# Batch statistics in attention, small bf16 counting products, expert tables in the mix stage, silu and gate through tanh

**Profile.** The page is one execution under the profiler, slowest core; times in us unless marked ns, Lnnn a source line. Parts: engine busy times, 40 slices in busy tenths (PEclk is TensorE's granted clock), DMA queues, the critical chain, the costliest instruction groups (busy, mean ns, idle before and its releaser), DMA issues. The chain is left out here.

```text
span 1664.3 us, 31273 instructions
## 1 busy us (share of the span) xinstructions
PE 1219.9 (73%) x7174; PEld 850.1 (51%) x7175; DVE 1199.9 (72%) x2442; ACT 698.4 (42%) x2002; POOL 727.8 (44%) x694
## 2 busy tenths in 40 slices
PE   0034465987887888756778722999999999999565
PEld 0034453565655556533445411777777777777122
DVE  7989923787886778765868632777777777777487
ACT  3344413776776777751222100333333333333233
POOL 7466622222221222001756634666666666666000
PEclk9997567999999999777988865999999999999788
DMA  3000038656566465411010102777778767776796
GB/s 94 0 1 0 0 96 147 121 103 120 92 127 104 94 124 90 77 37 38 26 19 19 20 7 81 261 260 261 259 254 265 267 218 247 243 256 215 302 388 231
DMA packets 81136, 231.47 MB, mean 139 GB/s; under 512 B 19280, under 2 KB 20177, under 8 KB 78738
## 3 DMA queue, kind: packets, MB, share of 16 engines
q1 hardware_dynamic: 50642, 152.55, 35.5%
q0 software_dynamic: 30400, 77.84, 13.7%
HBM read 245.68 MB, written 67.73 MB: 188 GB/s over the span
## 5 line engine op out<-in xcount | busy, mean ns | idle before, releaser
L1433 PE MATMUL d_pG<-d_W,d_XT 128*128 x1280 | 305.4, 382 | 0.2 <-issue 0.2
L558 ACT ACTIVATE b_E<-b_pS,b_negmax 128x256 f32<-128x256 f32 x512 | 235.7, 474 | 138.0 <-DVE b_negmax L491 137.4
L1433 PEld LDWEIGHTS d_pG<-d_W,d_XT 128*128 128x128 f32 x1280 | 232.3, 192 | 26.0 <-issue 0.8
L491 DVE TENSOR_REDUCE b_negmax<-b_pS 128x2 f32<-128x512 f32 x256 | 172.5, 674 | 98.9 <-PE b_pS L627 98.5
L1301 POOL DMA_INDIRECT d_X<-h,d_sourcec x168 | 163.2, 971 | 96.6 <-issue 70.4
L1310 POOL DMA_INDIRECT choices<-d_Y,d_destc x160 | 162.6, 1016 | 85.0 <-issue 73.3
L312 PE MATMUL a_ps<-a_G,a_U 128*64 128x32 f32 x1024 | 57.9, 294 | 160.7 <-DVE a_U L244 127.7
L452 POOL TENSOR_TENSOR b_mul<-b_mul 128x256 f32<-128x256 f32 x32 | 23.2, 725 | 330.5 <-DVE b_mul L487 330.5
L1447 PE MATMUL d_pY<-d_W,d_interT 128*128 x320 | 164.6, 596 | 3.0 <-DVE d_Y L1269 2.4
L858 POOL DMA_INDIRECT lists<-c_entryc,c_pos x128 | 125.0, 977 | 85.1 <-issue 48.4
L1259 DVE RECIPROCAL d_inter<-d_inter 128x128 f32<-128x128 f32 x160 | 152.4, 953 | 5.5
(11 more groups left out here) (258 smaller groups left out, 2390.2 us busy)
## 6 DMA issues: line engine op xcount, KB each, us to landing
d_W<-in_w_experts SPq DMA_DIRECT2D x160, 768.0 KB
b_qk<-qk_parts SPq DMA_DIRECT2D x256, 128.0 KB, 4.8
e_G<-choices SPq DMA_DIRECT2D x16, 2048.0 KB, 10.3
qk_parts<-b_split SPq DMA_DIRECT2D x32, 512.0 KB, 3.1
h<-y SPq DMA_DIRECT2D x16, 256.0 KB
out<-e_o SPq DMA_DIRECT2D x16, 256.0 KB, 9.6
d_X<-h,d_sourcec POOLq DMA_INDIRECT x168, 3.5
choices<-d_Y,d_destc POOLq DMA_INDIRECT x160, 4.4
```

Of the source, the lines that this page charges most:

```text
L491: V_.tensor_reduce(negmax[:, j % 2, g], pS[:, j % 2, g], AX.X, ALU.max, negate=True).then_inc(s_max, 1)
L558: ins = A_.activation(E[:, j % 2, g, s], pS[:, j % 2, g, s], ACT.Exp, bias=negmax[:, j % 2, g, s:s + 1], accum_out=sums[:, j % 2, g, s:s + 1])
L1433: ins = T_.matmul(pG[:, u % 2, 0:2 * INTER], XT[:, u % 2, j * P:(j + 1) * P], W[:, bass.ds(at, 1), j * 2 * INTER:(j + 1) * 2 * INTER].rear ...
```

**Starting point.**

| what | before |
| --- | --- |
| median of 3 runs | 1653.71 us (1652.5 to 1659.41) |
| the profiled execution: its time, its span | 1667.77 us, 1664.3 us |
| TensorE, VectorE, ScalarE, GpSimd busy in the span | 73%, 72%, 42%, 44% |
| attention, 225 to 742 us: TensorE, VectorE busy of 517 us | 414.92, 361.12 us |
| 742 to 766 us, attention's end to the first output product: TensorE, VectorE busy of 24 us | 3.32, 16.73 us |
| mix loop and tables, 766 to 1020 us: TensorE, VectorE, GpSimd busy of 254 us | 163.97, 157.54, 135.42 us |
| mix stage's shared expert: reciprocal, one tile | 964 ns |
| one of the two counting products of a tile (128 x 64, bf16) | 0.21 us |
| VectorE's waits for list scatters to land, 766 to 990 us | 29.2 us in 7 waits |

**Reference program.**

```python
# attention, after the two softmaxes
y = out.transpose(0, 2, 1, 3).reshape(b, e, s)
yg = y.reshape(b, H, e // H * s)
mean = jnp.mean(yg, axis=-1, keepdims=True)
var = jnp.var(yg, axis=-1, keepdims=True)
yn = ((yg - mean) * jax.lax.rsqrt(var + 1e-05)).reshape(b, e, s)
yn = yn * gamma[None, :, None] + beta[None, :, None]
y = (yn * (1.0 - INIT_LAMBDA)).reshape(b, s, e)
return y @ wo.T
# experts
logits = x @ gate_w.T
topv, topi = jax.lax.top_k(logits, TOP_K)
rw = jax.nn.softmax(topv, axis=-1)
gu = jnp.einsum('nh,eih->nei', x, gu_w)
gate, up = (gu[..., :I], gu[..., I:])
inter = jax.nn.silu(gate) * up
out = jnp.einsum('nei,ehi->nh', inter * W[:, :, None], dp_w)
sh_inter = jax.nn.silu(x @ sh_gate_w.T) * (x @ sh_up_w.T)
out = out + jax.nn.sigmoid(x @ sh_gate1_w.T) * (sh_inter @ sh_down_w.T)
```

**Patch.**

- Attention: after each tile of `y`, VectorE takes its statistics (`bn_stats`), and one slot later their aggregate, into `tok_mv`. The mix stage starts with the group product.
- Entry table of the mix stage: one instruction for sixteen.
- Counting: `onehot` is bf16; TensorE adds up its 8 slices in each of the two counting products (16 small products a tile), and the reduction to `chosen` is gone.
- Expert tables: `place_experts` holds what stood at the start of the expert stage's VectorE stream; it runs in the mix stage, ahead of the last step. In the expert stage the loads of expert weights wait for the three copied table rows alone, and no more for the lists.
- silu and the gate: `0.5 * (1 + tanh(x / 2))` for `1 / (1 + exp(-x))`, so an exponential, an addition, a reciprocal and two products become a tanh and two fused instructions.

```diff
@@ attention_phase, VectorE, after a tile of y
+                        dve.wait_ge(s_y, n + 2)
+                        dve.sem_inc(passed_v, 1)
+                        V_.bn_stats(bna[:], y[:, bass.ds(n, 1)].rearrange("p o n -> p (o n)")).then_inc(s_bn, 1)
+                    done = half_done(c, par, j, LAG + 1)
+                    if done:
+                        n = done[2]
+                        dve.wait_ge(s_bn, n + 1)
+                        dve.sem_inc(passed_v, 1)
+                        V_.bn_aggr(mva[:], bna[:]).then_inc(s_mv, 1)
+                        dve.wait_ge(s_mv, n * 2 + 1)
+                        V_.tensor_copy(tok_mv[:, bass.ds(n, 1)].rearrange("p o a -> p (o a)"), mva[:]).then_inc(s_mv, 1)
@@ mix_phase, VectorE, ahead of the tiles
-                for t in range(TILES):
-                    do(st, V_.tensor_scalar(entry[:, t * TOPK:(t + 1) * TOPK], cst("choice"), float(P * TOPK * t), None, ALU.add), False)
-
-                for t in range(TILES):
-                    do(st, V_.bn_stats(bna[:, t], y[:, t]), False)
-                st.wait(dve)
-                dve.sem_inc(passed, 1)
-                for t in range(TILES):
-                    do(st, V_.bn_aggr(tok_mv[:, t], bna[:, t]), False)
-                assert st.n == TOKEN_STATS
-                st.wait(dve)
+                do(st, V_.scalar_tensor_tensor(entry[:].rearrange("p (t k) -> p t k", k=TOPK), bc(cst("count")[:, 0:TILES], 2, TOPK),
+                                               float(P * TOPK), bc(cst("choice"), 1, TILES), ALU.mult, ALU.add), False)
@@ mix_phase, VectorE, each tile
-                        do(q, V_.tensor_tensor(onehot[:], bc(cst("experts"), 1, TOPK), bc(topf[:], 2, EXPERTS), ALU.is_equal))
                         with nc.allow_low_precision(reason="zeros and ones"):
-                            do(q, V_.tensor_reduce(chosen[:], onehot[:].rearrange("p k e -> p e k"), AX.X, ALU.add), False)
+                            do(q, V_.tensor_tensor(onehot[:], bc(cst("experts"), 1, TOPK), bc(topf[:], 2, EXPERTS), ALU.is_equal), False)
...
-                        do(q, V_.tensor_scalar(rc[:, par], ex[:], 1.0, None, ALU.add))
-                        do(q, V_.reciprocal(rc[:, par], rc[:, par]))
+                        do(q, V_.tensor_scalar(rc[:, par], ex[:, INTER:INTER + 1], 0.5, 0.5, ALU.mult, ALU.add), False)
...
-                        do(q, V_.tensor_tensor(inter[:], rc[:, par, 0:INTER], pR[:, GATE:GATE1], ALU.mult))
-                        do(q, V_.tensor_tensor(inter[:], inter[:], pR[:, UP:GATE], ALU.mult), False)
+                        do(q, V_.scalar_tensor_tensor(inter[:], ex[:, 0:INTER], 1.0, pR[:, GATE:GATE1], ALU.add, ALU.mult))
+                        do(q, V_.scalar_tensor_tensor(inter[:], inter[:], 0.5, pR[:, UP:GATE], ALU.mult, ALU.mult), False)
...
+                    if isinstance(base, int) and c == LAST - 1:
+                        dve.wait_ge(s_rk, TILES * RK)
+                        place_experts(dve, V_, keep, where, consts)
@@ mix_phase, ScalarE and TensorE
-                        A_.activation(ex[:], pR[:, GATE:JOINT], ACT.Exp, scale=-1.0).then_inc(s_ex, 1)
+                        A_.activation(ex[:], pR[:, GATE:JOINT], ACT.Tanh, scale=0.5).then_inc(s_ex, 1)
...
-                        T_.matmul(pC[:, 0:EXPERTS], beforeb[:], chosen[:], start=True, stop=True)
-                        T_.matmul(pC[:, EXPERTS:2 * EXPERTS], onesb[:], chosen[:], start=True, stop=True).then_inc(counted, 1)
+                        for i, which in enumerate((beforeb, onesb)):
+                            for k in range(TOPK):
+                                ins = T_.matmul(pC[:, i * EXPERTS:(i + 1) * EXPERTS], which[:], onehot[:, k],
+                                                start=(i == 0 and k == 0), stop=(k == TOPK - 1), skip_group_check=True)
+                        ins.then_inc(counted, 1)
@@ expert_phase, VectorE (the instructions of place_experts, unchanged, left its start)
                 dve.wait_ge(turned, 1)
                 for i, bank in enumerate(table_banks):
-                    do(V_.tensor_copy(tab[:, i], bank), False)
+                    do(V_.tensor_copy(tab[:, i], bank), i == 2)
+                V_.tensor_copy(new[:, 0:1], new[:, 1:2]).then_inc(tabled, 1)
...
-                    V_.tensor_scalar(inter[:, w], ex[:], 1.0, None, ALU.add).then_inc(s_r, 1)
-                    dve.wait_ge(s_r, t * 3 + 1)
-                    V_.reciprocal(inter[:, w], inter[:, w]).then_inc(s_r, 1)
-                    dve.wait_ge(s_r, t * 3 + 2)
-                    V_.tensor_tensor(inter[:, w], inter[:, w], pG[:, w, 0:INTER], ALU.mult).then_inc(s_r, 1)
-                    dve.wait_ge(s_r, t * 3 + 3)
-                    V_.tensor_tensor(inter[:, w], inter[:, w], pG[:, w, INTER:2 * INTER], ALU.mult).then_inc(s_in, 1)
+                    V_.scalar_tensor_tensor(inter[:, w], ex[:], 1.0, pG[:, w, 0:INTER], ALU.add, ALU.mult).then_inc(s_r, 1)
+                    dve.wait_ge(s_r, t + 1)
+                    V_.scalar_tensor_tensor(inter[:, w], inter[:, w], 0.5, pG[:, w, INTER:2 * INTER], ALU.mult, ALU.mult).then_inc(s_in, 1)
@@ expert_phase, the other engines
-                pool.wait_ge(st_s, ROWS)
-                sp.wait_ge(ready, 1)
+                sp.wait_ge(tabled, 1)
-                    A_.activation(ex[:], pG[:, u % 2, 0:INTER], ACT.Exp, scale=-1.0).then_inc(s_ex, 1)
+                    A_.activation(ex[:], pG[:, u % 2, 0:INTER], ACT.Tanh, scale=0.5).then_inc(s_ex, 1)
-                pe.wait_ge(st_s, ROWS)
```

More of the change, by code:

```diff
@@ L323, with attention_phase @@
 INIT_LAMBDA = 0.8
-def attention_phase(nc, hT, y, wq, wq_loaded, w_qkv, rope_in, parts, lambdas, consts):
+def attention_phase(nc, hT, y, tok_mv, wq, wq_loaded, w_qkv, rope_in, parts, lambdas, consts):
     with ExitStack() as ctx:
@@ L346, in attention_phase @@
         maskb, identb = sb("maskb", [P, 2, P], BF16), sb("identb", [P, P], BF16)
+        bna, mva = sb("bna", [P, 6]), sb("mva", [P, 2])
         lam = sb("lam", [P, 4, HD])
@@ L361, in attention_phase @@
         s_scores, s_max, s_exp, s_small, s_d = (sem(n) for n in ("scores", "max", "exp", "small", "mixed"))
+        s_bn, s_mv, passed_v = sem("y_stats"), sem("y_mean_var"), sem("passed_dve")
         s_t, s_dt, s_pv, s_ot, s_back, s_y = (sem(n) for n in ("mixed_t", "mixed_t_evac", "pv", "pv_evac", "pv_back", "y"))
@@ L368, in walk @@
         def walk(engine, slot):
-            for j in range(LAG):
+            for j in range(PEEL):
                 slot(0, 0, j)
             with engine.Fori(0, BATCH // 2 - 1) as i:
-                for j in range(LAG, HEAD_PAIRS):
+                for j in range(PEEL, HEAD_PAIRS):
                     slot(i * 2, 0, j)
@@ L377, in walk @@
                     slot(i * 2 + 1, 1, j)
-                for j in range(LAG):
+                for j in range(PEEL):
                     slot(i * 2 + 2, 0, j)
-            for j in range(LAG, HEAD_PAIRS):
+            for j in range(PEEL, HEAD_PAIRS):
                 slot(BATCH - 2, 0, j)
-            for j in range(HEAD_PAIRS + LAG):
+            for j in range(HEAD_PAIRS + PEEL):
                 slot(BATCH - 1, 1, j)
@@ L699, in qk_columns @@
     return order.reshape(-1)
-LAG_T, LAG_PV, LAG, HEAD_PAIRS = 3, 4, 6, HEADS
+LAG_T, LAG_PV, LAG, PEEL, HEAD_PAIRS = 3, 4, 6, 7, HEADS
 QUAD, HALF = 4, HEADS // 2
@@ L729, with mix_phase @@
 SPARE = 128
-def mix_phase(nc, hT, y, keep, d, consts):
+def mix_phase(nc, hT, y, tok_mv, keep, where, d, consts):
     with ExitStack() as ctx:
@@ L746, in mix_phase @@
         gb = sb("gb", [P, 2, 2, 2])
-        bna = sb("bna", [P, TILES, 6])
-        tok_mv = sb("tok_mv", [P, TILES, 2])
         gmean, diff, gvar, grstd = (sb(n, [P, TILES]) for n in ("gmean", "diff", "gvar", "grstd"))
@@ L760, in mix_phase @@
         negtop, wsum = sb("negtop", [P, 1]), sb("wsum", [P, 2])
-        onehot, picked = sb("onehot", [P, TOPK, EXPERTS]), sb("picked", [P, TOPK, EXPERTS])
-        chosen = sb("chosen", [P, EXPERTS], BF16)
+        onehot, picked = sb("onehot", [P, TOPK, EXPERTS], BF16), sb("picked", [P, TOPK, EXPERTS])
         R = sb("R", [P, EXPERTS])
@@ L766, in mix_phase @@
         entryc = sb("entryc", [P, 2, TOPK], I32)
-        ex, rc, inter = sb("ex", [P, INTER + 1]), sb("rc", [P, 2, INTER + 1]), sb("inter", [P, INTER])
+        ex, rc, inter = sb("ex", [P, INTER + 1]), sb("rc", [P, 2, 1]), sb("inter", [P, INTER])
         interT = sb("interT", [P, INTER])
@@ L779, in mix_phase @@
         s_z, s_ln, s_rt, s_si, s_rk = (sem("dve_" + n) for n in ("z", "norm", "route", "silu", "rank"))
-        Z, LN, RT, SI, RK = 2, 4, 6, 4, 7
+        Z, LN, RT, SI, RK = 2, 4, 5, 3, 7
         z_turned, z_taken, hs_taken, joined = sem("z_turned"), sem("z_taken"), sem("hs_taken"), sem("wo")
@@ L878, in _ @@
                 do(st, V_.memset(carry, 0.0), False)
-                for t in range(TILES):
```

(101 more changed lines are left out.)

**Forecast.** It placed the gain at two seams where one engine works in series, with GpSimd's scatters filling mix tiles and TensorE the expert loop: -10.5 - 5.8 + 4 - 2 - 1 = -15.3 us, so 1638 us, range 1625 to 1651.

**After the run.** Change in run time: -1.6%.

The changed kernel takes 1623.67 us (median of 4 runs, 1621.63 to 1630.21) for 1653.11 us of the kernel before (4 runs): a ratio of 0.9838, 95% interval 0.9811 to 0.9865, so 26.8 us less (22 to 31). The two medians alone differ by 29.4 us; the text goes by the ratios, which come with an interval. 15.3 us were forecast.

The account below looks back on a forecast made before the run.

Parts of the forecast that it names:

- the stretch ahead of the first output product: Between attention's end and the first output product: moving the row statistics into attention takes 10.5 us off, if weight loads have landed.
- the tables: Seam to the experts: the tables, which ran alone before the list reads, move under the last list scatters, 5.8 us off.
- the statistics in attention: Attention: sixteen times 0.60 + 0.15 + 0.16 us of moved VectorE work is 15 us, of which 4 us lengthen the path.
- the earlier weight loads: Start of the expert stage: weight loads start earlier, but the first tile then waits for its gathered rows; nothing added.
- the shorter silu in the expert loop: Expert loop: TensorE is busy 510 of 525 us, so the silu only shortens fill and drain, 1 us off.
- over 2 us per tile less of VectorE in the mix loop: Mix loop: VectorE loses reduction, reciprocal and one pass, but GpSimd's scatters fill most of a tile; 2 us off in all.
- the sixteen small products: Mix loop, TensorE nearly full: sixteen small products for two, an estimated 1 to 1.5 us.

**Why the forecast had the direction right and the size too small.**

The main cause of the measured 26.8 us is the work of one engine that stood alone between stages and was moved under other work. The statistics are the larger part: taken alone on the kernel before, with the one-instruction entry table, they made it 13.1 us faster (10 to 16), and in the traces the stretch from the last tile of `y` to the first output product fell from 23.4 to 13.0 us. Undoing tables, weight loads and expert silu together cost 11.9 us, with some 5 us of uncertainty, of which the traces place 10.2. The mix loop's counting and silu are worth the rest, 1.8 us, with some 4 us of uncertainty: two kernels that differ in nothing else took 0.9921 and 0.9910 of the kernel before. For these three parts the forecast had 6.5, 6.8 and 2 us, so both misses go the same way and none hid another. The median of 1623.67 us lies 1.3 us below its range of 1625 to 1651 us; the measured ratio times the median that it started from, 1653.71 us, is 1626.9 us, just inside.

- The forecast took 10.5 us off the stretch ahead of the first output product. Traces: 10.6 us in the whole change. Right; the weight loads, which it wanted landed by then, were the last wait of the first transpose and held it for about half a microsecond (input ready at 751.61, start at 752.23).
- It took 5.8 us off for the tables. Traces: 11.6 to 5.8 us. Right.
- It added 4 us for the statistics in attention. This term was too large. VectorE's sixteen statistics, aggregates and copies add about 1 us of work per tile, but at most tiles they fell into a gap: after each `y` VectorE stood 0.71 us until the next scores came, and from `y` to the next maximum it is 1.45 us with the statistics for 1.40 without. At a granted clock of 1.00 a half batch, from one tile of `y` to the next, takes 27.66 us with them and 27.64 without. Only the last two halves, where the scores come sooner, pay: 24.1 for 23.3 us at nearly the same clock (0.86 and 0.87), and 16.7 for 16.4. With 0.03 us for each of the other halves that makes about 1.5 us, an estimate from these numbers. Attention as a whole, 416 to 427 us with the statistics and 418 and 422 without, can't show it, since a half takes up to 3 us more where the granted clock is 0.89. In the profile of the whole change the last half but one took 27.8 us, at a clock of 0.56.
- It counted nothing for the earlier weight loads, since the first blocks would wait for their gathered rows. They do; but the stretch to the first gate and up product is 14.5 us for 16.2 with these loads held back, mostly because the second block's rows land 1.4 us after the first's for 2.6. That the gathers are less disturbed when the weights no longer start among them is my reading; no run held the loads back alone.
- It counted 1 us for the shorter silu in the expert loop, at fill and drain. Mis-sized: 3.1 us (509.2 to 506.1), the same in every trace with the new silu. Most of it is the fill: the first block's result is copied 8.3 to 9.3 us after the first gate and up product with the new silu, 10.5 to 11.3 us with the old (8.4 for 10.5 us where the granted clock of the first 4 us is alike, 0.72 and 0.71). The blocks then follow 3.13 us apart, before and after, with TensorE full.
- It counted 2 us for over 2 us per tile less of VectorE in the mix loop, because GpSimd's eight scatters fill a tile. This mechanism held. The two profiles differ by 20 us in this loop, which looked like the opposite; but putting its old code back into the changed kernel cost 5.6 us, with some 6 us of uncertainty, and from the first tile's top 8 to the last's it took 176 and 178 us with the old code, 175, 175 and 180 with the new. The 195 us in the profile before belonged to that one execution. Where VectorE's work was cut, it waits for GpSimd instead: 15.9 us for 3.1. The forecast also called TensorE nearly full here and put 1 to 1.5 us per tile on the sixteen small products; TensorE is busy for 143 of the 195 us in the loop before, and the products take 0.63 us per tile at full clock for 0.22.

With the sizes measured the sum is -10.6 - 5.8 + 1.5 - 1.7 - 3.1 - 1.8 = -21.5 us, just short of the measured interval of 22 to 31 us. Some 5 us of the 26.8 are not placed, most of them with the statistics, for which the run says 13.1 us (10 to 16) and the traces 10.4 - 1.5 = 8.9. Attention and the mix loop, which vary by 6 to 11 us between traces, may hide them; that is not shown.

**What to carry to other kernels.**

Look for the stretches between stages where one engine works and the others have nothing to do: here their length could be read from one trace to within 0.7 us, and what they held cost only about 1.5 of 10 us where the same engine already waited at the right moment. Price moved work by the gap at the very place where it lands, not by the engine's mean load over the stage; the gap can be smaller at a stage's end, as in the last two halves here. And before a difference of two traces is explained, set both profiled executions against their kernels' medians, and set the granted clock beside each length: here 20 us of "gain" in one loop belonged to one execution, and halves of attention with the same code took 27.7 us at a clock of 1.00 and 30.4 at 0.89.

**What the runs showed of the hardware.**

- The 16 counting products (64 columns, bf16, 8 to a set of weights) take 0.63 us from the first's start to the last's end at full clock, 0.03 us from one start to the next, where two took 0.22 us; single products in the profile read 0.2 us, so their lengths overlap and must not be added up.
- List scatters land late in places: in every trace tiles of 12 to 18 us stand among those of 11, mostly with VectorE waiting up to 10 us for a scatter to land that had been issued two tiles earlier, though the last scatter of the stage landed within 5.8 us of its issue (974.94; the reads that wait for it start at 980.71). What delays the others stays open; it wasn't tried.
- The length of a half batch of attention, from one tile of `y` to the next, goes with TensorE's mean granted clock in it: 27.1 to 27.7 us at 1.00, 28.6 to 28.8 at 0.96, 29.2 to 29.6 at 0.92 or 0.93, 30.4 to 30.6 at 0.89, in the eight traces alike (of the 15 halves of a trace, the fourth, the eighth and the last three are left out; they differ from the others at the same clock).
